# High parts first in the steps of three products, and another order of the mask's banks

## The diff under test

Three helpers take products in another order. `project` takes the eight products with high tokens first, waits for the low tokens, and takes the last four. `score_piece` takes two products of high parts, waits for the query's low part, takes two with it, waits for the piece's low part, and takes two with that. `value_piece` waits at its start for the high part of the probabilities, takes the products of high parts, waits for the piece's low part, takes those, and waits for the low part of the probabilities ahead of the last two. The callers wait for the high part where they waited for the low one. `self_scores` writes the mask into banks 1, 2, 3 and then 0; the key copy, which reads bank 0, is waited for only ahead of bank 0, and the query copy behind the masks.

```diff
-            def project(bank, w_high, w_low, col):
+            def project(bank, w_high, w_low, col, lows):
                 for c in range(KD):
-                    sh, sl = t_hi[:, c * P:(c + 1) * P], t_lo[:, c * P:(c + 1) * P]
-                    wh, wl = w_high[:, c, col:col + D], w_low[:, c, col:col + D]
-                    eng.matmul(bank[:, :], sh, wh, start=c == 0, stop=False)
-                    eng.matmul(bank[:, :], sh, wl, start=False, stop=False)
-                    last = eng.matmul(bank[:, :], sl, wh, start=False, stop=c == KD - 1)
+                    high = t_hi[:, c * P:(c + 1) * P]
+                    eng.matmul(bank[:, :], high, w_high[:, c, col:col + D], start=c == 0, stop=False)
+                    eng.matmul(bank[:, :], high, w_low[:, c, col:col + D], start=False, stop=False)
+                go.wait_ge(tok_low, lows)
+                for c in range(KD):
+                    last = eng.matmul(bank[:, :], t_lo[:, c * P:(c + 1) * P], w_high[:, c, col:col + D], start=False,
+                                      stop=c == KD - 1)
                 return last
...
                 if half == 0:
-                    go.wait_ge(q_low, b + 1)
+                    go.wait_ge(q_high, b + 1)
...
+                go.wait_ge(ctx_high, n + 1)
                 for j in range(2):
-                    kk = 2 * half + j
-                    th, tl = hi[:, s, j * 512:(j + 1) * 512], lo[:, s, j * 512:(j + 1) * 512]
-                    qh, ql = (q[:, kk * P:(kk + 1) * P] for q in (q1_hi, q1_lo))
-                    go.wait_ge(ctx_high, n + 1)
-                    eng.matmul(bank, qh, th, start=kk == 0, stop=False)
-                    eng.matmul(bank, ql, th, start=False, stop=False)
-                    go.wait_ge(*low_of(n))
-                    last = eng.matmul(bank, qh, tl, start=False, stop=kk == 3)
+                    eng.matmul(bank, of_q(q1_hi, j), part(hi, j), start=half == 0 and j == 0, stop=False)
+                go.wait_ge(q_low, b + 1)
+                for j in range(2):
+                    eng.matmul(bank, of_q(q1_lo, j), part(hi, j), start=False, stop=False)
+                go.wait_ge(*low_of(n))
+                for j in range(2):
+                    last = eng.matmul(bank, of_q(q1_hi, j), part(lo, j), start=False, stop=half == 1 and j == 1)
                 last.then_inc(spent, 1)
...
-                if half == 0:
-                    go.wait_ge(probT_low, 4 * b + g + 1)
-                    if b and g == 0:
-                        go.wait_ge(crossed, b)
+                go.wait_ge(probT_high, 4 * b + g + 1)
+                if b and g == 0:
+                    go.wait_ge(crossed, b)
+                go.wait_ge(ctx_high, n + 1)
                 for u in range(2):
...
+                    eng.matmul(bank_o[:, :], of_p(pT_hi, u), part(hi, u), start=i == 0 and u == 0, stop=False)
+                go.wait_ge(*low_of(n))
+                for u in range(2):
+                    eng.matmul(bank_o[:, :], of_p(pT_hi, u), part(lo, u), start=False, stop=False)
+                go.wait_ge(probT_low, 4 * b + g + 1)
+                for u in range(2):
+                    last = eng.matmul(bank_o[:, :], of_p(pT_lo, u), part(hi, u), start=False,
+                                      stop=i == NPT - 1 and u == 1)
                 last.then_inc(spent, 1)
...
-                go.wait_ge(kT_ready, b + 1)
-                go.wait_ge(qT_ready, b + 1)
                 go.wait_ge(rope_parts, 2 * b + 2)
...
-                for j in range(4):
+                for j in (1, 2, 3, 0):
+                    if j == 0:
+                        go.wait_ge(kT_ready, b + 1)
                     eng.matmul(bank_b[j][:, :].rearrange("p (g t) -> p g t", g=HG), ident_b[:, :],
                                mask_b[:, :].unsqueeze(1).to_broadcast([P, HG, T]), start=True, stop=False)
+                go.wait_ge(qT_ready, b + 1)
```

More of the change, by code:

```diff
@@ L239, in perceiver @@
         low_of = lambda n: (low_dve, low_count(n, "d")) if LOW_BY[n % NPB] == "d" else (low_pool, low_count(n, "p"))
+        parts = lambda b: [slice(0, D)] if b < NB - 1 else [slice(0, D // 2), slice(D // 2, D)]
         out_bank = lambda b: bank_s[0] if b >= WIDE else bank_b[2]
         expert_bank = lambda b: bank_s[1] if b >= WIDE else bank_b[3]
-        parts = lambda b: [slice(0, D)] if b < NB - 1 else [slice(0, D // 2), slice(D // 2, D)]
         every_fourth = lambda ap, j: ap.rearrange("p (g j d) -> p g j d", g=HG, j=4)[:, :, j, :]
@@ L334, in score_piece @@
                         go.wait_ge(probT_low, 4 * b)
+                part = lambda t, j: t[:, s, j * 512:(j + 1) * 512]
+                of_q = lambda q, j: q[:, (2 * half + j) * P:(2 * half + j + 1) * P]
+                go.wait_ge(ctx_high, n + 1)
                 for j in range(2):
-                    kk = 2 * half + j
-                    th, tl = hi[:, s, j * 512:(j + 1) * 512], lo[:, s, j * 512:(j + 1) * 512]
-                    qh, ql = (q[:, kk * P:(kk + 1) * P] for q in (q1_hi, q1_lo))
-                    go.wait_ge(ctx_high, n + 1)
-                    eng.matmul(bank, qh, th, start=kk == 0, stop=False)
-                    eng.matmul(bank, ql, th, start=False, stop=False)
-                    go.wait_ge(*low_of(n))
-                    last = eng.matmul(bank, qh, tl, start=False, stop=kk == 3)
+                    eng.matmul(bank, of_q(q1_hi, j), part(hi, j), start=half == 0 and j == 0, stop=False)
[5 more added lines that the diff above has]
+                    last = eng.matmul(bank, of_q(q1_hi, j), part(lo, j), start=False, stop=half == 1 and j == 1)
                 last.then_inc(spent, 1)
@@ L356, in value_piece @@
                 s = n % SPLIT
-                if half == 0:
-                    go.wait_ge(probT_low, 4 * b + g + 1)
-                    if b and g == 0:
-                        go.wait_ge(crossed, b)
-                for u in range(2):
[L362 to L369, removed]
+                part = lambda t, u: t[:, s, u * 512:(u + 1) * 512]
+                of_p = lambda p, u: p[:, g % 2, (2 * half + u) * P:(2 * half + u + 1) * P]
+                go.wait_ge(probT_high, 4 * b + g + 1)
+                if b and g == 0:
+                    go.wait_ge(crossed, b)
+                go.wait_ge(ctx_high, n + 1)
+                for u in range(2):
+                    eng.matmul(bank_o[:, :], of_p(pT_hi, u), part(hi, u), start=i == 0 and u == 0, stop=False)
[6 more added lines that the diff above has]
+                                      stop=i == NPT - 1 and u == 1)
                 last.then_inc(spent, 1)
@@ L393, in project_in @@
                 if j == 0:
-                    go.wait_ge(tok_low, 2 * b + 1)
+                    go.wait_ge(tok_high, 2 * b + 1)
                     go.wait_ge(w_low, 12)
@@ L402, in project_in @@
                         go.wait_ge(attended, b)
-                project(bank_b[j], w_hi, w_lo, j * D).then_inc(projected, 1)
+                project(bank_b[j], w_hi, w_lo, j * D, 2 * b + 1).then_inc(projected, 1)
             def turn_roped(k):
@@ L456, in project_out @@
             def project_out(b):
-                go.wait_ge(tok_low, 2 * b + 2)
+                go.wait_ge(tok_high, 2 * b + 2)
                 go.wait_ge(w_low, 14)
@@ L464, in project_out @@
                     go.wait_ge(y_moved, 4 * b + 3)
-                project(out_bank(b), wc_hi, wc_lo, 0).then_inc(attended_raw, 1)
+                project(out_bank(b), wc_hi, wc_lo, 0, 2 * b + 2).then_inc(attended_raw, 1)
             def turn_third(b):
```

## What the kernel has to compute

```python
x = x + softmax(layernorm(x) @ ctx.T) @ ctx                # cross-attention, 2048 rows a batch
q, k, v = project(layernorm(x)); q, k = rope(q), rope(k)   # self-attention, 16 heads of 32
x = x + (softmax(mask(q @ k.T * scale)) @ v) @ Wc
x = x + gated_experts(layernorm(x))                        # 2 of 8 experts
```

## Baseline

| | before |
| --- | --- |
| time, median of 3 runs (lowest to highest) | 809.1 us (808.9 to 811.4) |
| profiled execution: time, span | 808.47 us, 806.4 us |
| TensorE matmul busy | 776.2 us (96%) |
| TensorE weight load busy | 629.3 us (78%) |
| VectorE busy | 652.4 us (81%) |
| ScalarE busy | 518.5 us (64%) |
| GpSimd busy | 264.9 us (33%) |
| chain that ended last | PE 82%, DVE 9%, ACT 5%, issue 2% |

### Profiler output for the unedited kernel

The page is one execution under the profiler, slowest core; times in us unless marked ns, Lnnn a source line. Parts: engine busy times, 40 slices in busy tenths (PEclk is TensorE's granted clock), DMA queues, the critical chain, the costliest instruction groups (busy, mean ns, idle before and its releaser), DMA issues.

```text
span 806.4 us, 13743 instructions
## 1 busy us (share of the span) xinstructions
PE 776.2 (96%) x4866; PEld 629.3 (78%) x4866; DVE 652.4 (81%) x1330; ACT 518.5 (64%) x959; POOL 264.9 (33%) x182
## 2 busy tenths in 40 slices
PE   8999999999999999999999999999999999999987
PEld 7987787878878787887878787787878777777766
DVE  5567897979889797988889797988979789778662
ACT  5554947568494856759495766948486584848340
POOL 2223324342333334332424334143243423324120
PEclk9999999999999999999999999999999999999999
DMA  9885667575757676575856667575766655736011
GB/s 351 286 305 217 202 226 223 181 223 161 238 179 238 186 216 221 162 241 172 245 173 231 206 181 237 159 222 185 240 197 208 211 168 198 248 108 194 1 27 53
DMA packets 63588, 159.65 MB, mean 198 GB/s; under 512 B 22305, under 2 KB 22817, under 8 KB 63521
## 3 DMA queue, kind: packets, MB, share of 16 engines
q1 hardware_dynamic: 62480, 158.10, 61.1%
q10 hardware_dynamic: 1040, 0.69, 0.3%
HBM read 154.57 MB, written 4.19 MB: 197 GB/s over the span
## 4 chain that ended last, share of the span: by engine, by line
PE 82%; DVE 9%; ACT 5%; issue 2%; DMA 1%; POOL 0%; DVEq 0%; SPq 0%
PE bank_self L313 7%; PE bank_self L315 7%; PE bank_self L314 7%; PE bank_scores L343 7%; PE bank_scores L340 7%; PE bank_scores L341 7%; PE bank_cross_out L366 6%; PE bank_cross_out L369 6%; PE bank_cross_out L367 6%; PE bank_self L306 4%; PE bank_transposed L306 4%; PE bank_scores L306 3%; PE bank_self L430 2%; PE bank_self L380 2%; PE bank_self L424 2%
## 5 line engine op out<-in xcount | busy, mean ns | idle before, releaser
L524 ACT ACTIVATE ctx_high<-ctx_raw 128x1024 fp32r<-128x1024 f32 x256 | 268.5, 1081 | 34.3 <-PE bank_scores L343 20.9
L905 POOL TENSOR_TENSOR ctx_low<-ctx_raw,ctx_high 128x1024 fp32r<-128x1024 f32 x64 | 162.9, 2546 | 316.2 <-ACT ctx_high L524 316.1
L679 DVE TENSOR_TENSOR ctx_low<-ctx_raw,ctx_high 128x1024 fp32r<-128x1024 f32 x192 | 237.9, 1249 | 13.8 <-ACT ctx_high L524 13.6
L366 PE MATMUL bank_cross_out<-ctx_high,cross_probT_high 128*128 128x512 f32 x256 | 109.3, 427 | 10.2 <-DVE cross_probT_low L727 10.0
L340 PE MATMUL bank_scores<-ctx_high,cross_qT_high 128*128 128x512 f32 x256 | 107.5, 420 | 0.0
L369 PE MATMUL bank_cross_out<-ctx_low,cross_probT_high 128*128 128x512 f32 x256 | 101.0, 395 | 0.0
L367 PE MATMUL bank_cross_out<-ctx_high,cross_probT_low 128*128 128x512 f32 x256 | 100.4, 392 | 0.0
L343 PE MATMUL bank_scores<-ctx_low,cross_qT_high 128*128 128x512 f32 x256 | 100.4, 392 | 0.0
L341 PE MATMUL bank_scores<-ctx_high,cross_qT_low 128*128 128x512 f32 x256 | 100.0, 390 | 0.0
L313 PE MATMUL bank_self<-wqkv_high,tokensT_high 128*128 128x512 f32 x192 | 76.4, 398 | 0.5 <-DVE tokensT_low L763 0.5
L606 ACT ACTIVATE self_scores<-bank_self,self_max 128x128 f32<-128x128 f32 x256 | 73.4, 422 | 2.5 <-DVE self_max L790 2.5
(11 more groups left out here) (132 smaller groups left out, 1530.6 us busy)
## 6 DMA issues: line engine op xcount, KB each, us to landing
ctx_raw<-ctxT SPq DMA_DIRECT2D x128, 512.0 KB, 4.0
ctx_raw<-ctxN SPq DMA_DIRECT2D x128, 512.0 KB, 4.4
ctx_raw<-wdT SPq DMA_DIRECT2D x12, 512.0 KB, 5.5
x_in<-x SPq DMA_DIRECT2D x16, 256.0 KB, 5.4
expert_A<-expA SPq DMA_DIRECT2D x31, 128.0 KB, 3.2
expert_B<-expB SPq DMA_DIRECT2D x31, 128.0 KB, 3.0
out<-x_normed_third SPq DMA_DIRECT2D x15, 256.0 KB, 5.3
ctx_raw<-wc SPq DMA_DIRECT2D x2, 512.0 KB, 6.6
```

The lines of the kernel that those rows point to most:

```text
L366: eng.matmul(bank_o[:, :], ph, vh, start=g == 0 and tile == 0, stop=False)
L524: eng.activation(hi[:, n % SPLIT, :], raw[:, slot, :], ACT.Copy).then_inc(ctx_high, 1)
L679: eng.tensor_tensor(lo[:, n % SPLIT, :], raw[:, C_PLACE[n] % RAW, :], f32(hi[:, n % SPLIT, :]), ALU.subtract).then_inc(low_dve, 1)
L905: eng.tensor_tensor(lo[:, n % SPLIT, :], raw[:, C_PLACE[n] % RAW, :], f32(hi[:, n % SPLIT, :]), ALU.subtract).then_inc(low_pool, 1)
```

## Expected

The prediction took TensorE, busy 96% of the span, to bound the kernel, so only waiting could be won: about nothing from the rounds and 2.9 us at the edges, giving 806.2 us, range 800.5 to 809.5.

## Timing with the edit

Run time stayed within half a per cent, down by 0.44%.

| | before | after |
| --- | --- | --- |
| time, median of 11 runs (lowest to highest) | 809.1 us (807.0 to 811.4) | 805.9 us (803.6 to 807.5) |
| profiled execution: time, span | 808.47 us, 806.4 us | 807.48 us, 805.4 us |
| TensorE matmul busy | 776.2 us | 778.7 us |
| chain that ended last | PE 82%, DVE 9%, ACT 5% | PE 76%, ACT 9%, DVE 9% |

The ratio is 0.9956, with a 95% interval of 0.9944 to 0.9969: 3.2 us by the medians.

A forecast was written before the change was run, and what follows sets the result against it.

The forecast's parts named there:

- The value step's own gain: In each steady round, the value step starts at the high copy, about 0.7 us earlier; 8 to 10 us over 12 to 14 rounds.
- the rounds give it back: In the steady rounds, most of the 8 to 10 us is lost again inside the same round, leaving about nothing.
- Where it is given back: At the transposes of a round's last softmax exponentials, held by ScalarE without idle time; TensorE waits 0.7 us longer there.
- The edges: Outside the steady rounds: projections, key copy, first and last batches keep their gain, 2 to 4 us together, say 2.9.
- The projections: Their waits for low tokens go and the gain stays: 0.5 and 0.5 us.
- The key copy: TensorE's wait for this copy goes and the gain stays: 0.7 us.
- no such pin follows: At the projections' and key copy's waits, no later step held by another engine takes the gain back.
- the first and last batches: Their steps stand in another order, so they add something to the 2 to 4 us; no size of its own.
- The one at 812 us: Everything given back; first products behind new waits 0.1 us late, two steps in 16 batches, 3.2 us; no chance of its own.
- The one at 801 us: The pin in the rounds is loose and they keep 0.6 us each; no chance of its own.

## Review

### Why the prediction was right, and where it was not

**The time.** 806.2 us was forecast and 805.9 us measured; the change of 2.9 us was 3.2 us, ratio 0.9956 (0.9944 to 0.9969).

**The main cause.** The kernel got faster because projections near its end no longer wait for the low tokens: four of them give 2.2 us of the 2.8 us that the two traces differ by between common steps, and with the projections' new order alone the kernel took 807.04 us beside 808.67. The mask's order gives 0.16 us more. The big wait, 10.0 us for the low probabilities in the value step, is gone too, but the first eleven batches, 509.16 us long, became only 0.27 us shorter. With the value step changed alone the kernel took 807.26 us, 0.1 to 2.4 us less by the interval, so the medians by themselves don't set it apart from the projections; its trace is 0.20 us shorter between the first and the last mask step, and the rest of its lead stood ahead of the first, where a transfer landed in time and the clock stayed up.

**The value step's own gain** was put at 0.7 us a round, since it can start at the high copy. Right: it started 0.73 us earlier.

**That the rounds give it back** was right, and shown: in a pair of kernels, without and with the change, that both left 128 of 1024 columns in some copies of ScalarE and subtractions of VectorE and had ScalarE's steps in another order, the difference grew from 3.2 to 9.75 us; 4.61 us of it lie in seven rounds that differ by 0.19 us in the full kernels. A round that was looked at kept 0.75 us.

**Where it is given back** was the step that failed. The prediction named one place, the last transposes of the softmax exponentials in a round, held by ScalarE, and had TensorE wait there 0.7 us longer. In the trace after TensorE waits there 0.27 us, only 0.10 more than before. It had stood 0.50 us at the first transposes of exponentials (ScalarE) and 0.36 us at the first self-attention values, and at these values, 4.6 us earlier, the gain was gone: counted from the step that writes the mask at the round's start they come 8.17 us later, and 8.20 in the kernel before. VectorE holds them. From 366.70 to 371.39 it works without a gap behind the high copy: the maxima, a normalization, a context piece's low part and then the low part that these values need. The prediction read ScalarE's rows alone. That the rounds give about nothing came out right because VectorE was full behind the same copy too. Had one freed ScalarE at the last transposes alone, these rows say that VectorE would still have stopped TensorE; no run tried it.

**The edges.** 2 to 4 us were expected, 2.9 in the sum, and 2.8 us are found between common steps (3.2 by the medians); the sum is close by luck, as its terms were off both ways. The projections were put at 1.0 us, read off TensorE's own waits, and gave 2.2, since a wait in that view lacks the part hidden under the passage of the product ahead: where the matmul rows have 0.54, 0.54 and 0.25 us, the weight loads show 0.78, 0.78 and 0.67, and 0.74, 0.73 and 0.54 were won. The key copy was put at 0.7 us. The mask step that had this wait, in the thirteenth batch, then waited 0.51 us for VectorE, and TensorE lost the 0.19 us that it won 3 us later; what the mask's order gave, 0.16 us, came in the last batch. So "no such pin follows" was wrong there. The remaining 1.2 us, for the first and last batches, had no row behind them; 0.44 us are found, over the first twelve batches.

**The rivals.** The one at 812 us had everything given back and products that start late in the new order. In the pair with less work for ScalarE and VectorE the value step starts 0.73 us earlier and the round keeps 0.75, so there they don't. The one at 801 us had the rounds keep 0.6 us each; the full kernel kept 0.27 us over eleven. With less work for the other engines the changed kernel took 802.25 us, but that is another kernel, and only its difference to its own partner counts.

The Trainium skill's page "Perfetto Trace Analysis", in the note at its head, calls matmul busy time a bad metric for how close a kernel is to roofline, because matmuls are pipelined. These traces agree in so far as TensorE's busy time rose from 776.2 to 778.7 us while the time fell.

### What to carry to other kernels

Before a wait is counted as gain, follow the engine on to the next thing that it waits for, on every other engine: a wait of 10.0 us vanished, and 0.2 to 0.3 us came of it, because two other engines held the steps behind it. A wait is worth removing where the steps behind it hang on TensorE itself, as at the end of the program, where four waits of under 0.8 us gave 2.2 us, while a fifth among them, of 0.46 us, went into the next wait for VectorE. Read such waits at the weight loads, where more of them is seen than at the matmuls. To test what holds an engine, make the suspected engines' work smaller in a pair of kernels, one with the change and one without, and see whether the difference grows.

### What the runs showed of the hardware

In two kernels, without and with the change, ScalarE and VectorE took the steps of a round in another order (834.1 and 827.8 us). VectorE's normalization came ahead of the maxima there, and an instruction of 0.54 us took 2.42 us. GpSimd's and VectorE's rows of the one without the change, in its timeline, one fence for each:

```profile
322.88 2.37 POOL L905 TENSOR_TENSOR ctx_low<-ctx_raw,ctx_high 128x1024 fp32r<-128x1024 f32 x1
```

```profile
323.11 2.42 DVE L673 TENSOR_SCALAR x_normed_first<-x_in,stats 128x512 f32<-128x512 f32 x1
```

It started while GpSimd's subtraction ran, and ended at 325.53, 0.28 us behind GpSimd's end at 325.25. In the kernel before GpSimd's subtraction ran from 317.05 to 319.42 and the normalization started at 321.04, when it was over:

```profile
321.04 0.54 DVE L673 TENSOR_SCALAR x_normed_first<-x_in,stats 128x512 f32<-128x512 f32 x1
```

The Trainium skill's page "SBUF — State Buffer", section "SBUF: two separate sides", says that VectorE (in some kinds of instruction) and GpSimd share a pair of ports as an exclusive lock, and whoever starts first keeps it for the whole instruction. The rows agree: 1.88 us more, and GpSimd's instruction at its usual 2.37 us. In the same trace the normalization at 420.63, when GpSimd's row was idle, took 0.55 us. In the rounds of that kernel the maxima came behind the long instruction, which is a part of why it was slower.
